# Attention with gated state: values spread in four-byte numbers, x normalised one tile ahead, unread matmuls in pauses

### What is the reference?

```python
x = x + attn(layernorm(x))          # x: 2 x 4096 x 256
x = x + ffn(layernorm(x))
# attn: q = silu(x@Wq), k = silu(x@Wk), v = x@Wv, f = sigmoid(x@Wf1@Wf2), per head of 16
def step(S, qkvf):
    S = ft[..., :, None] * S + kt[..., :, None] * vt[..., None, :]
    return S, einsum('bhk,bhkv->bhv', qt, S)
# o * sigmoid(x@Wg1@Wg2), RMS norm over each head, * norm_weight, @ Wo
```

### Which lines change?

Values are kept in four bytes (`v_f`, now one buffer a batch) and spread by a four-byte matmul from all 128 partitions; the split into three parts (ScalarE, VectorE, GpSimd) and the 12 stacking DMAs a tile go. The normalisation of x (`head_norm`) is done a tile earlier, right behind its statistics, and GpSimd's power for it moves to unit 10. ScalarE evicts the queries ahead of the statistics of x1. Matmuls whose results nobody reads (`keep_busy`) stand at five places: two in the last tile's tail, two in the fold, one at the start of the experts.

```diff
-        sel = sb("sel", [3 * QUAD, 4, P], bf16)
+        sel = sb("sel", [P, D, P])
...
-        v_f = sb("v_f", [P, EG, TILE])
-        v_r = sb("v_r", [P, EG, TILE])
-        v_p = sb("v_p", [P, 3, EG, TILE], bf16)
-        v_s = [sb(f"v_s{b}", [3 * QUAD, 4, EG, TILE], bf16) for b in range(BATCH)]
+        v_f = [sb(f"v_f{b}", [P, EG, TILE]) for b in range(BATCH)]
...
 # GpSimd
-                    if head and u == 0:
-                        head_rstd(n + 1)
-                    if head and u in (18, 19):
-                        third_part(n + 1, u - 18)
-                    if tail and u == 20:
+                    if ahead and u == 10:
+                        head_rstd(n + 2)
+                    if tail and u == 23:
                         tail_rstd(n - 1)
...
 # ScalarE, values
-                    nc.scalar.activation(v_f[:, g, :], bank[:], ACT.Copy, scale=w_scl[:, 4:5])
-                    nc.scalar.activation(v_p[:, 0, g, :], bank[:], ACT.Copy, scale=w_scl[:, 4:5]).then_inc(s_ppfree, 1)
+                    evac(n, b, 2 + g, v_f[b][:, g, :], ACT.Copy, w_scl[:, 4:5])
...
 # ScalarE, during
                 if head:
-                    head_norm(n + 1)
+                    turned(n + 1, 1 - b)
                 if tail:
                     tail_sq(n - 1, 1)
-                if head:
-                    turned(n + 1, 1 - b)
-                if tail:
                     tail_rms(n - 1)
                 if head:
                     values(n + 1, 1 - b)
                 if ahead:
                     head_stats(n + 2)
+                if ahead:
+                    head_norm(n + 2)
                 if head:
-                    second_part(n + 1)
                     thin(n + 1, 1 - b)
                 forget(n, b, 1)
-                if tail:
-                    tail_stats(n - 1)
                 if head:
                     query(n + 1, 1 - b, 0)
                     query(n + 1, 1 - b, 1)
+                if tail:
+                    tail_stats(n - 1)
...
 # VectorE
-                    if head and u in (11, 13):
-                        head_rest(n + 1, 1 - b, (u - 11) // 2)
...
 # TensorE
-                nc.tensor.matmul(vb[(u - aways(u)) % 2][:], sel[:, u % 4, :], v_s[b][:, u % D // 4, u // D, :], start=True,
+                nc.tensor.matmul(vb[(u - aways(u)) % 2][:], sel[:, u % D, :], v_f[b][:, u // D, :], start=True,
                                  stop=True).then_inc(s_vb, 1)
...
+            def keep_busy(count):
+                for _ in range(count):
+                    nc.tensor.matmul(vb[0][:], ident[:], w_o[:].rearrange("p c n -> p (c n)"), start=True, stop=True)
+
             for g in range(EG):
                 tail_ms(n, g)
+            keep_busy(6)
             for s in range(SUB):
                 tail_wo(n, s)
+            keep_busy(5)
...
 # fold
+            pe.wait_ge(s_dl, NDT)
+            keep_busy(7)
             pe.wait_ge(s_v, 4)
...
             largest(2)
+            keep_busy(9)
...
 # experts
             hidden(0, 0, 0, 3)
+            for _ in range(16):
+                nc.tensor.matmul(ps_o[:], ones_c[:], m_c[:, 0:512], start=True, stop=True)
             turn(0, 6)
```

More of the change, by code:

```diff
@@ L94, in sem @@
             return ctx.enter_context(nc.semaphore(name))
-        sel_f = sb("sel_f", [3 * QUAD, 4 * P])
-        sel = sb("sel", [3 * QUAD, 4, P], bf16)
+        sel = sb("sel", [P, D, P])
         red = sb("red", [P, FOUR, QUAD])
@@ L176, in attention @@
         s_ppfree = sem("s_ppfree")
-        s_vsplit = sem("s_vsplit")
-        s_vs = sem("s_vs")
         s_vb = sem("s_vb")
@@ L211, in attention @@
         s_ws = sem("s_ws")
-        s_vr = sem("s_vr")
-        s_v2 = sem("s_v2")
         s_xl = sem("s_xl")
         CARRIES = UNITS // 4
-        STACKED = 12 * 16
         WLOADS = 13
@@ L248, in _ @@
         def _(sp):
-            for dst, src in ((ident[:], c_ident), (sel_f[:], c_sel), (red[:].rearrange("p a b -> p (a b)"), c_red),
+            for dst, src in ((ident[:], c_ident), (sel[:].rearrange("p a b -> p (a b)"), c_sel), (red[:].rearrange("p a b -> p (a b)"), c_red),
                              (bm[:], c_bm)):
@@ L278, in store @@
                 sp.dma_start(x1_v[b, :, bass.ts(it, SUB), :], x1[:]).then_inc(s_x1st, 16)
[L280 to L289, removed]
             def put_values(n, b):
-                sp.wait_ge(s_vr, (n + 1) * EG)
-                sp.dma_start(v_dram[b].rearrange("g p t -> p g t"), v_f[:]).then_inc(s_vst, 16)
+                sp.wait_ge(s_ppfree, n * PP_STEPS + 2 + EG)
+                sp.dma_start(v_dram[b].rearrange("g p t -> p g t"), v_f[b][:]).then_inc(s_vst, 16)
             def spread_values(n, b, a):
@@ L309, in _ @@
             put_values(0, 0)
-            stack(0, 0)
             for a in range(NVD):
@@ L323, in during @@
                         load_res(n, it, b)
-                    if u == 23 and head:
-                        stack(n + 1, 1 - b)
                     if u == 30 and tail:
@@ L365, in tail_rstd @@
                 nc.gpsimd.tensor_tensor(rstd2[:], veps2[:], mhalf[:], ALU.pow).then_inc(s_rstd2, 1)
[L367 to L372, removed]
             def away_kv(n, it, b, u):
@@ L381, in away_kv, with heavy @@
                 nc.gpsimd.tensor_tensor(kv_p[:, a % 2, :], v_d[:, a % NVD, :], k_s[b][:, u // D, :], ALU.mult).then_inc(s_kvp, 1)
-            def heavy(n, it, b, tail, head):
+            def heavy(n, it, b, tail, head, ahead):
                 pool.wait_ge(s_ppfree, n * PP_STEPS + 9)
@@ L394, in heavy @@
                         away_kv(n, it, b, u + 3)
-                    if head and u == 0:
-                        head_rstd(n + 1)
-                    if head and u in (18, 19):
-                        third_part(n + 1, u - 18)
-                    if tail and u == 20:
+                    if ahead and u == 10:
+                        head_rstd(n + 2)
+                    if tail and u == 23:
                         tail_rstd(n - 1)
             head_rstd(0)
-            for g in range(EG):
-                third_part(0, g)
+            head_rstd(1)
             def body(it, first, last):
-                heavy(it * 2, it, 0, not first, True)
-                heavy(it * 2 + 1, it, 1, True, not last)
+                heavy(it * 2, it, 0, not first, True, not last)
+                heavy(it * 2 + 1, it, 1, True, not last, not last)
             passes(pool, body)
@@ L486, in values @@
                 if not none_before(n):
-                    act.wait_ge(s_vsplit, n)
-                    act.wait_ge(s_vs, n * STACKED)
                     act.wait_ge(s_vst, n * 16)
+                if not (isinstance(n, int) and n < 2):
+                    act.wait_ge(s_vb, (n - 1) * NK)
                 for g in range(EG):
-                    act.wait_ge(s_ppfull, n * PP_STEPS + 3 + g)
-                    bank = pp[(b * PP_STEPS + 2 + g) % 2]
-                    nc.scalar.activation(v_f[:, g, :], bank[:], ACT.Copy, scale=w_scl[:, 4:5])
-                    nc.scalar.activation(v_p[:, 0, g, :], bank[:], ACT.Copy, scale=w_scl[:, 4:5]).then_inc(s_ppfree, 1)
+                    evac(n, b, 2 + g, v_f[b][:, g, :], ACT.Copy, w_scl[:, 4:5])
             def thin(n, b):
                 evac(n, b, 4, low[:], ACT.Copy, w_scl[0:48, 5:6])
[L500 to L504, removed]
             def query(n, b, g):
@@ L589, in _ @@
             head_stats(1)
+            head_norm(1)
             values(0, 0)
@@ L592, in _ @@
             query(0, 0, 0)
-            second_part(0)
             query(0, 0, 1)
@@ L615, in _ @@
             dve.wait_ge(s_wload, 16 * WLOADS)
-            nc.vector.tensor_copy(sel[:].rearrange("p a b -> p (a b)"), sel_f[:])
             for c in range(EG):
@@ L657, in head_low @@
                                                ALU.mult, ALU.subtract).then_inc(s_xl, 1)
[L659 to L663, removed]
             def tail_gate(n, b, g):
@@ L769, in _ @@
             both(head_low, 0, 0)
-            both(head_rest, 0, 0)
             def body(it, first, last):
@@ L819, in head @@
                 elif step < 9:
-                    if step in (4, 5) and 0 in halves:
-                        pe.wait_ge(s_vr, n * EG + step - 3)
                     if step == 2 and 0 in halves:
@@ L900, in heavy @@
             def heavy(n, b, tail, head_next, cov):
-                pe.wait_ge(s_vs, n * STACKED + STACKED)
+                pe.wait_ge(s_ppfree, n * PP_STEPS + 2 + EG)
                 for u in range(UNITS):
@@ L1171, in _, with keep_busy @@
                 take(last)
+            def keep_busy(count):
+                for _ in range(count):
+                    nc.tensor.matmul(turn[2][:], ident[:], fq[:, 0, 0:512], start=True, stop=True)
+            pe.wait_ge(s_dl, NDT)
+            keep_busy(7)
             pe.wait_ge(s_v, 4)
             pe.wait_ge(s_ev, step[0] - BY_ACT)
-            pe.wait_ge(s_dl, NDT)
             for half in range(2):
@@ L2006, in constants @@
```

(6 more changed lines are left out.)

### Where does the old version spend its time?

One profiled execution on the slowest core, in us unless ns is written; L12 is line 12 of the kernel. 1 busy time (PEld: TensorE's weight loads), 2 busy tenths in 40 slices (PEclk: granted clock), 3 DMA queues, 4 the chain that ended last, 5 costly groups with the idle time before them and its releaser, 6 DMA issues.

```text
span 3079.4 us, 104433 instructions
## 1 busy us (share of the span) xinstructions
PE 2648.7 (86%) x39235; PEld 1948.9 (63%) x39235; DVE 2733.0 (89%) x8176; ACT 1882.7 (61%) x3575; POOL 1893.4 (61%) x2194
## 2 busy tenths in 40 slices
PE   4677767777776564799999999999999999999999
PEld 1222332232232243688888888888888888888888
DVE  4989999899998956899999999999999999999996
ACT  5455555555545233667767767767776776676774
POOL 3999888999889901454555555455555555555554
PEclk8788888787787786899999999999999999999999
DMA  4233333333233230000000000000000000000000
GB/s 143 92 106 110 99 96 95 106 111 102 92 100 95 80 104 13 13 23 23 16 24 23 18 22 23 18 22 23 18 21 23 23 17 23 23 18 22 23 15 16
DMA packets 118569, 156.76 MB, mean 51 GB/s; under 512 B 15168, under 2 KB 82784, under 8 KB 117696
## 3 DMA queue, kind: packets, MB, share of 16 engines
q1 hardware_dynamic: 118208, 151.11, 15.5%
HBM read 104.94 MB, written 33.55 MB: 45 GB/s over the span
## 4 chain that ended last, share of the span: by engine, by line
PE 57%; DVE 2%; issue 1%; POOL 0%; DVEq 0%; ACT 0%; POOLq 0%
PE ps_h L1723 7%; PE ps_a L1737 7%; PE ps_o L1748 7%; PE ps_o L1749 7%; PE ps_o L1750 7%; PE ps_h L1725 7%; PE ps_h L1724 7%; PE ps_s L1702 5%; PE ps_s L1699 1%; DVE i L1804 0%; DVE stage L1875 0%; DVEq L1866 0%; PE ps_s L1711 0%; DVE uh L1862 0%; DVE vl L1865 0%
## 5 line engine op out<-in xcount | busy, mean ns | idle before, releaser
L1525 POOL TENSOR_TENSOR gp<-stage,gp 128x512 f16<-128x512 f32 x512 | 593.9, 1160 | 872.7 <-DVE uh L1862 507.5
L1723 PE MATMUL ps_h<-ext,down_t 128*128 128x128 f16 x4096 | 717.3, 220 | 14.4 <-ACT stage L1615 14.4
L1724 PE MATMUL ps_h<-ext,down_t 128*128 128x128 f16 x4096 | 715.9, 220 | 0.0
L1725 PE MATMUL ps_h<-ext,down_t 128*128 128x128 f16 x4096 | 715.8, 220 | 0.0
L391 POOL TENSOR_TENSOR prod<-state,q_s 128x512 f32<-128x512 f32 x512 | 642.1, 1268 | 91.5 <-DVE state L727 89.6
L1615 ACT ACTIVATE stage<-ps_h,scl 128x512 f32<-128x512 f32 x512 | 350.4, 685 | 468.3 <-PE ps_h L1725 461.8
L1748 PE MATMUL ps_o<-up_s,gp 128*128 128x256 f16 x2048 | 558.5, 273 | 5.2 <-POOL gp L1525 3.2
L1750 PE MATMUL ps_o<-up_s,gp 128*128 128x256 f16 x2048 | 558.6, 273 | 0.0
L1749 PE MATMUL ps_o<-up_s,gp 128*128 128x256 f16 x2048 | 558.5, 273 | 0.0
L1723 PEld LDWEIGHTS ps_h<-ext,down_t 128*128 128x128 f16 x4096 | 401.8, 98 | 49.3 <-ACT stage L1615 14.5
L1875 DVE SCALAR_TENSOR_TENSOR stage<-ps_a,scl,stage 128x512 f32<-128x512 f32 x512 | 381.2, 745 | 45.9 <-PE ps_a L1737 45.8
(11 more groups left out here) (230 smaller groups left out, 5359.3 us busy)
## 6 DMA issues: line engine op xcount, KB each, us to landing
v_d<-v_dram SPq DMA_DIRECT2D x192, 256.0 KB
v_s<-v_p SPq DMA_DIRECT2D x192, 64.0 KB, 2.0
x_in<-in_L_attn_x SPq DMA_DIRECT2D x16, 512.0 KB, 4.0
v_dram<-v_f SPq DMA_DIRECT2D x16, 512.0 KB, 3.1
x_res<-in_L_attn_x SPq DMA_DIRECT2D x16, 512.0 KB, 5.9
x2t_dram<-x2t SPq DMA_DIRECT2D x16, 512.0 KB, 3.0
x_dram<-x SPq DMA_DIRECT2D x16, 512.0 KB, 4.2
exs<-x2t_dram SPq DMA_DIRECT2D x64, 128.0 KB, 2.0
```

The source lines that it names most:

```text
L1525: nc.gpsimd.tensor_tensor(gp[i][:, 1, :, ts], gh[i][:, j], gp[i][:, 0, :, ts], ALU.subtract).then_inc(s_gl, 1)
L1723: nc.tensor.matmul(out_k, down_t[:, 0, c, l, :], xt[i][:, 0, c, :], start=c == 0, stop=False)
L1724: nc.tensor.matmul(out_k, down_t[:, 0, c, l, :], xt[i][:, 1, c, :], start=False, stop=False)
L1725: last = nc.tensor.matmul(out_k, down_t[:, 1, c, l, :], xt[i][:, 0, c, :], start=False, stop=c == EG - 1)
```

### How fast was the old version?

| | |
|---|---|
| median of 3 runs | 3089.32 us (3088.74 to 3089.78) |
| profiled execution: time, span | 3081.25 us, 3079.4 us |
| PE busy | 2648.7 us (86%) |
| DVE busy | 2733.0 us (89%) |
| ACT busy | 1882.7 us (61%) |
| POOL busy | 1893.4 us (61%) |
| mean granted TensorE clock | 0.911 |

### Faster or slower?

Change in run time: +2.7%.

The changed kernel takes 3171.83 us (median of 4 runs, 3171.58 to 3172.76) against 3089.46 us in the same comparison: ratio 1.0267, 95% interval 1.025 to 1.0285, so 82 us slower. The profiled execution took 3171.58 us, with a span of 3169.8 us.

The account below looks back on a forecast made before the run. The prediction took VectorE's work and its wait for TensorE in attention as the bound. Attention gains 23 + 40 less about 14, 49 us; unread matmuls some 5; in all 54 us, giving 3035 us, range 2980 to 3088.

Parts of the forecast that it names:

- VectorE and its wait for the spread set the pace of a tile: Attention, some 1100 us: VectorE busy 897.50 of 1000 us, plus 80.0 us waiting for spread values, decides the time.
- the remainder pass goes, 23 us: Attention: VectorE loses a 723 ns pass, run twice in each of 16 tiles, gaining 23 us.
- the 49 us forecast for the attention: Attention's net gain: 23 us of VectorE work plus 40 of waiting, less about 14 for new collisions.
- both holds of TensorE: Attention: TensorE waits of 72.1 us (normalised x) and 77.0 us (query's eviction), ahead of spreads in its queue, lose their cause.
- half of VectorE's 80 us of waiting comes back: Attention: up to 80 us of VectorE's wait for spread values could return; 40 us counted as gain.
- a spread costs up to 1.1 us more: Attention: each four-byte spread on TensorE costs up to 1.1 us above today's 430 ns, 337 us in all.
- new collisions: Attention: bursts of other matmuls still make VectorE wait for spreads; about 14 us taken off the gain.
- a busier TensorE is granted nearly the full clock: Attention: old TensorE work shrinks to 556 us, spreads add some 260, leaving TensorE below VectorE.
- The rival: Attention: clock stays low, TensorE needs 1041 us per 1000; time about 3135 us. Chance of slower: 0.13.
- the unread matmuls bring some 5 us: Matmuls nobody reads fit their pauses and keep the clock up in stretches such as one at 0.66: some 5 us.

### Why was the prediction wrong?

The forecast was 3035 us, a gain of 54; the kernel took 3171.83, a loss of 82.

The main cause: the change moved GpSimd's power for the normalisation of x1 (x with the attention's output added) from unit 20 to unit 23 of a tile's 32 in its in-order program. With that one line put back, the changed kernel took 3076.32 us, 95.5 us less and 8.5 us under the kernel before. The same line moved alone in the old kernel cost 88 us (3174.37). The power, 1.0 us long, waits for GpSimd's place in its program, not for its data: in one tile of the changed kernel the variance was ready at 652.5 us and the power began at 659.47, 7 us later; with the line put back it began 2.0 us later. TensorE, held at the transposes of x1 for 8.6 us a tile, can't issue the spreads of the values behind them, VectorE waits for those, and GpSimd, busy some 57 us of a 72 us tile, then waits for VectorE's scan. The second cause is the four-byte spread, which cost 59 us with the power put back. A reading that no run tests by itself: GpSimd's lag behind VectorE can hide a late product, and the transposes tie the two together in every tile.

In the kernel before the power came late too, 5.7 us after the variance, but TensorE had by then stood 5.50 us at the query's eviction; let go at 605.27 us, it worked until 611.67 and stood only 1.32 us at the transposes:

```profile
602.92 0.30 ACT L456 ACTIVATE veps<-lvar,eps 128x4 f32<-128x4 f32 x1
605.27 2.74 PE L833 MATMUL pp<-xt,w_parts 128*128 128x512 f16 x6 [5.50 <-ACT q_s L417]
608.93 1.02 POOL L365 TENSOR_TENSOR rstd<-veps,mhalf 128x4 f32<-128x4 f32 x1
612.99 0.66 PE L869 MATMUL pm<-ident,x 128*128 128x128 f32 x4 [1.32 <-ACT x L476]
```

Step by step:

- That VectorE and its wait for the spread set the pace of a tile held. After, VectorE was busy 807.30 us and waited 185.5 us for the spread, of 1000 us.
- That the remainder pass goes, 23 us, is not in doubt, but was not measured alone. With cheap two-byte spreads of the high halves (low halves left out) and the power at unit 20, the whole change gave 68 us (3017.12 against 3084.82), 48 of them in the attention, which ended at 1066.4 us of the span for 1114.8. VectorE's wait for the spread was then 48.4 us for 80.0. So the 49 us forecast for the attention were reached where the power is early and the spread cheap; its terms were not measured apart.
- That both holds of TensorE, by the normalised x and by the query's eviction, lose their cause and half of VectorE's 80 us of waiting comes back is the step that failed: the later power stood in the diff and was put at nothing. The holds by x (72.1 us) and by the query (77.0 us) went, and VectorE's wait rose from 80.0 to 185.5 us. A hold that is taken away lets TensorE run to the next one. That next one was the transposes of x1, 26.8 us in 1000 before and 120.0 after, and the late power lengthens it. Queries evicted first, alone in the old kernel, made it 32 us slower, not faster. What the earlier normalisation of x is worth was not tried alone.
- That a spread costs up to 1.1 us more was right in size: 0.71 us (1.14 for 0.43). In effect it was too cheap: 14 us were allowed for new collisions, while the four-byte spread cost 59 us with the power at unit 20 and 91 to 96 us at unit 23. The Trainium skill's "FP8 and Floating Point Precision", section "TensorE Precision Notes", says that true four-byte arithmetic takes four passes of the array. The trace agrees roughly: at the full clock the two records of a spread took 1.02 us, and six two-byte matmuls of the same length 1.46 us, 0.24 each.
- That a busier TensorE is granted nearly the full clock held in direction only: 0.88 for 0.79. The rival, that the clock stays low and TensorE becomes the bound, was not what happened: the clock rose, and TensorE sat idle a fifth of the stretch.
- That the unread matmuls bring some 5 us was right for the part that they can be seen to bring, and 11 us more came that the sum did not have. The first matmuls of the experts before and after, in the timelines of TensorE:

```profile
1196.99 0.61 PE L1699 MATMUL ps_s<-m_c,ones_c 128*128 128x512 bf16 x1 [10.33 <-DMA exs<-x2t_dram]
1197.39 2.77 PE L1702 MATMUL ps_s<-m_w,exs 128*128 128x512 f16 x6
```

```profile
1289.75 10.67 PE L1123 MATMUL ft<-fq,ident 128*128 128x512 f32 x18
1303.56 0.39 PE L1653 MATMUL ps_s<-m_c,ones_c 128*128 128x512 bf16 x1 [3.14 <-DMA exs<-x2t_dram]
1303.79 1.46 PE L1656 MATMUL ps_s<-m_w,exs 128*128 128x512 f16 x6
```

Six matmuls take 1.46 us behind the unread ones and 2.77 us behind a pause of 10.33 us; over the 10 us from there the granted clock was 1.00 after and 0.50 before. But the 25th of the 128 matmuls of `m_c` (L1699 before, L1653 after) starts 285.1 us after the first for 289.9 before, 4.8 us sooner, and the last of the 128 starts 1746.8 us after it for 1762.8. So 11 of the 16 us lie in a later stretch, with the same work and the full clock in both kernels, before and after (length, PE, PEld, DVE, ACT, POOL, clock, DMA, GB/s):

```profile
1487.00:2960.00 1473.00, 1466.27 (x28970) 1277.29 (x28971) 1371.71 (x5528) 1036.04 (x1804) 755.97 (x1134) 1.00 0.07 21
1589.00:3050.00 1461.00, 1461.00 (x28966) 1274.48 (x28964) 1371.88 (x5522) 1035.06 (x1803) 756.11 (x1134) 1.00 0.07 21
```

The clock does not explain these 11 us. The four kernels without unread matmuls took 1882.4 to 1884.0 us from the start of the experts to the end, the four with them 1864.9 to 1866.3; no run takes the unread matmuls alone, and the cause stays open. The fold paid for them with 1 to 4 us: 82.2 to 82.5 us without, 82.9 to 86.0 with.

The sum that the runs give: 68 us gained by all the rest, 59 lost to the four-byte spread, 95.5 lost to the late power, which is 87 us over the 3084.82 us of the kernel before in that comparison. The power's 95.5 hold the 36 us that the two cost only together; with cheap spreads it cost 59.

### What carries over to other kernels?

On engines that work in order, a small operation costs by its place and not by its length: read when its input is ready, when it runs, and who is held until then; a power of 1.0 us, put three units later in a loop of 16 tiles, cost 59 to 95 us, depending on what stood behind it. Before a removed hold is counted as gain, find the next wait of the same engine and see whether it has any slack left. The Trainium skill's "Perfetto Trace Analysis", section "Optimization Strategy", asks for the gaps of the engine in question and what releases them; here that has to be followed through four engines, from a gap of 6.77 us on VectorE back to GpSimd's program.

### What did the runs show of the hardware?

TensorE's granted clock fell in a hold of 8.56 us at the transposes of x1, and the work behind it was dearer. The clock was 1.00 (2.4 GHz) when TensorE stopped at 655 us, and 0.50 (1.2 GHz) when it worked again from 663 us; the first spread behind the hold took 1.91 us, where others of the same kernel took 1.02. But the clock also fell at 674 us, with TensorE recorded as busy from 664 us on. Windows of the changed kernel (length, PE, PEld, DVE, ACT, POOL, clock, DMA, GB/s):

```profile
655.00:659.00 4.00, 0.00 (x0) 0.00 (x0) 4.00 (x6) 0.00 (x0) 4.00 (x4) 1.00 0.40 130
663.00:667.00 4.00, 3.49 (x11) 2.29 (x12) 0.54 (x1) 0.45 (x1) 0.00 (x0) 0.50 0.00 0
668.00:673.00 5.00, 5.00 (x17) 1.41 (x16) 4.32 (x7) 4.04 (x6) 4.58 (x4) 1.00 0.05 18
675.00:680.00 5.00, 5.00 (x14) 1.62 (x14) 3.40 (x5) 1.20 (x2) 4.49 (x4) 0.50 0.68 224
```

A hold and dear matmuls make each other worse: late power and four-byte spreads cost 59 us each alone and 150 to 155 together. That the clock makes the 32 to 36 us between is not shown. With the power put back at unit 20, a hold of only 3.67 us was also followed by work at the low clock, 0.51 over the 6.1 us from 676.9 us.
